# Summing the two rope parts on VectorE instead of GpSimd in an attention and sparse FFN kernel

## The diff under test

The addition of the two rope parts is issued by VectorE, behind its three multiplications and a wait for their end, with the same tiles, widths and semaphores. GpSimd no longer has the steps `q` and `k`; it keeps `qh` and `kh`, the low parts.

```diff
                 e.scalar_tensor_tensor(shape(rb)[lower], raw[upper], sign, table(sin, upper), ALU.mult, ALU.mult).then_inc(free, 1)
+                work.wait_read(e, (kind, i))
+                width = NLIVE if kind == "k" else 2 * OWN
+                here = ra[:, r % 2, 0:width]
+                e.tensor_tensor(here, here, rb[:, r % 2, 0:width], ALU.add).then_inc(roped, 1)
...
-            def rope(kind, i):
-                r = rope_index[kind, i]
-                work.wait_read(e, (kind, i))
-                width = NLIVE if kind == "k" else 2 * OWN
-                here = ra[:, r % 2, 0:width]
-                e.tensor_tensor(here, here, rb[:, r % 2, 0:width], ALU.add).then_inc(roped, 1)
...
-                     "q": lambda p: rope("q", p), "k": lambda g: rope("k", g),
```

## What the kernel has to compute

```python
def _rope(t, pos):
    ang = pos[:, None] * inv_freq[None, :]
    cos, sin = jnp.cos(ang)[None, :, None, :], jnp.sin(ang)[None, :, None, :]
    t1, t2 = t[..., :half], t[..., half:]
    return jnp.concatenate([t1 * cos - t2 * sin, t1 * sin + t2 * cos], axis=-1)
q = _rope((x @ wq).reshape(B, S, 32, 128), pos)
k = _rope((x @ wk).reshape(B, S, 8, 128), pos)
v = (x @ wv).reshape(B, S, 8, 128)
scores = jnp.einsum('bqhgd,bshd->bhgqs', q.reshape(B, S, 8, 4, 128), k) * 128 ** -0.5
scores = jnp.where((j <= i) & (j > i - 128), scores, neg)
out = jnp.einsum('bhgqs,bshd->bqhgd', softmax(scores), v).reshape(B, S, 4096) @ wo
```

## Baseline

| what | us |
|---|---|
| median of 3 runs (lowest to highest) | 484.38 (468.78 to 489.77) |
| the profiled execution, its own time | 470.01 |
| its span on the slowest core, core 7 | 468.2 |
| PE busy | 435.3 (93%) |
| DVE busy | 306.4 (65%) |
| ACT busy | 271.9 (58%) |
| POOL busy | 226.6 (48%) |

### Its profile

One profiled execution on the slowest core, in us unless ns is written; L12 is line 12 of the kernel. 1 busy time (PEld: TensorE's weight loads), 2 busy tenths in 40 slices (PEclk: granted clock), 3 DMA queues, 4 the chain that ended last, 5 costly groups with the idle time before them and its releaser, 6 DMA issues.

```text
span 468.2 us, 7915 instructions; the slowest of 8 cores (463.0 to 468.2 us)
## 1 busy us (share of the span) xinstructions
PE 435.3 (93%) x2743; PEld 350.7 (75%) x2743; DVE 306.4 (65%) x704; ACT 271.9 (58%) x578; POOL 226.6 (48%) x225
## 2 busy tenths in 40 slices
PE   2797999999999999989999999999999998889997
PEld 2694655454477989869789988999899987658885
DVE  3658788877726655475767775867767767575553
ACT  2512666768622245451787777776958758454652
POOL 1611864000000566953765657656785833055781
PEclk9999899999999999999999999999999999999999
DMA  9568400000001686204312343334323112133431
GB/s 245 120 209 279 159 6 0 4 1 1 1 1 45 236 270 228 87 1 136 91 48 79 114 124 109 96 101 145 102 80 90 48 45 56 45 125 120 125 117 45
DMA packets 15235, 46.07 MB, mean 98 GB/s; under 512 B 2012, under 2 KB 4508, under 8 KB 14892
## 3 DMA queue, kind: packets, MB, share of 16 engines
q1 hardware_dynamic: 14844, 44.98, 31.1%
q10 hardware_dynamic: 352, 0.59, 0.5%
HBM read 42.58 MB, written 1.38 MB: 94 GB/s over the span
## 4 chain that ended last, share of the span: by engine, by line
PE 74%; DVE 12%; ACT 5%; issue 5%; DMA 2%; POOL 1%; DVEq 0%; SPq 0%; ACTq 0%
PE bank L492 54%; PE bank L582 4%; PE bank L600 3%; PE bank L559 3%; PE bank L786 3%; DVE a_max L897 2%; DMA x<-in_x 1%; PE bank L585 1%; PE bank L654 1%; PE bank L503 1%; ACT probs L1286 1%; PE bank L488 1%; ACT probs L1279 1%; DMA a_queries<-a_max_low 1%; PE bank L667 1%
## 5 line engine op out<-in xcount | busy, mean ns | idle before, releaser
L1359 POOL TENSOR_TENSOR w_low<-w_raw,w_high 128x256 fp32r<-128x256 f32 x112 | 83.6, 779 | 126.6 <-ACT w_high L1243 96.2
L1381 POOL TENSOR_TENSOR rope_straight<-rope_straight,rope_crossed 128x512 f32<-128x512 f32 (+1 forms) x24 | 32.9, 1371 | 44.8 <-DVE rope_crossed L1021 44.8
L897 DVE TENSOR_REDUCE a_max<-bank 128x1 f32<-128x384 f32 (+2 forms) x80 | 44.9, 629 | 6.7 <-PE bank L564 6.4
L1165 ACT ACTIVATE a_probs<-bank 128x512 f32<-128x512 f32 x72 | 38.6, 600 | 12.6 <-PE bank L582 8.6
L1279 ACT ACTIVATE probs<-probs,exp_bias 128x256 f32<-128x256 f32 x64 | 31.8, 501 | 16.6 <-DVE exp_bias L1041 16.6
L492 PE MATMUL bank<-z_high,w_high 128*128 128x256 f32 (+2 forms) x124 | 38.1, 307 | 0.0
L492 PE MATMUL bank<-z_high,w_low 128*128 128x256 f32 (+2 forms) x124 | 37.2, 300 | 0.0
L492 PE MATMUL bank<-z_low,w_high 128*128 128x256 f32 (+2 forms) x124 | 37.2, 300 | 0.0
L492 PE MATMUL bank<-z_high,b_wq_high 128*128 128x256 f32 x128 | 36.1, 282 | 0.0
L492 PE MATMUL bank<-z_low,b_wq_high 128*128 128x256 f32 x128 | 36.0, 281 | 0.0
L492 PE MATMUL bank<-z_high,b_wq_low 128*128 128x256 f32 x128 | 35.9, 280 | 0.0
(11 more groups left out here) (183 smaller groups left out, 1341.5 us busy)
## 6 DMA issues: line engine op xcount, KB each, us to landing
w_raw<-in_w SPq DMA_DIRECT2D x28, 512.0 KB, 4.8
b_wq_raw<-in_wq_b SPq DMA_DIRECT2D x16, 512.0 KB, 3.6
b_wo_raw<-in_wo_b SPq DMA_DIRECT2D x16, 512.0 KB, 3.6
b_wk_raw<-in_wk_b SPq DMA_DIRECT2D x8, 256.0 KB, 3.1
b_wv_raw<-in_wv_b SPq DMA_DIRECT2D x4, 512.0 KB, 4.3
a_queries<-a_q_part_high SPq DMA_DIRECT2D x8, 192.0 KB, 2.7
a_wq_raw<-in_wq_a SPq DMA_DIRECT2D x1, 1024.0 KB, 10.8
a_wo_raw<-in_wo_a SPq DMA_DIRECT2D x1, 1024.0 KB, 9.4
```

The costliest lines, as they stand in the source:

```text
L897: e.tensor_reduce(mx[:, t % 2, to:to + nh], by_head, AX.X, ALU.max).then_inc(free, 1)
L1165: e.activation(pf[:, (u + half) % 8], found[:, :], ACT.Exp).then_inc(free, 1)
L1359: last = e.tensor_tensor(low[part], raw[part], f32(high[part]), ALU.subtract)
L1381: e.tensor_tensor(here, here, rb[:, r % 2, 0:width], ALU.add).then_inc(roped, 1)
```

## Measured

Change in run time: +1.4%.

| | before | after |
|---|---|---|
| median of the runs (lowest to highest), us | 476.79 (468.78 to 489.77, 4 runs) | 475.63 (474.41 to 476.64, 4 runs) |
| ratio of comparable runs, 95% interval | | 1.0143 (1.0129 to 1.0156) |
| profiled execution: span of the slowest core, us | 468.2 | 473.4 |
| the same execution, mean span of the eight cores, us | 465.4 | 470.7 |

In some executions the cores of one die run at a lower granted clock and take longer; these lift the median of before, the ratio leaves them out, and the experiments compare the mean span of cores 0 to 3 over the five or six executions in which that die kept its clock.

The account below looks back on a forecast made before the run. TensorE was taken to bound the second attention; some 5 us lost in pairs without a key head, on the profiled 470.0 us, gave about 475 us, set to 474 us for possibly quicker VectorE subtractions, range 467 to 481.

Parts of the forecast that it names:

- the base: Whole kernel: the forecast sum starts from the profiled execution's 470.0 us.
- the pairs without a key head: Second attention: seven or eight such query pairs each lose 0.6 us to the later reciprocal, some 5 us.
- quicker subtractions on VectorE: Second attention: VectorE's subtractions may run quicker with GpSimd quiet, taking the sum from about 475 to 474 us.
- the pairs with a key head: Second attention: freeing GpSimd's queue ahead of the query's low part wins about what the later reciprocal costs; counted as nothing.
- The bound: Second attention, 205 to 400 us: TensorE is the bound, its longest waits 4.7 us in nine places, ahead of score matmuls.
- GpSimd's addition was hidden: Last query pair: GpSimd's 1.28 us addition is hidden, as ScalarE, which takes its result, is scaling until 389.85.
- The delay per pair: Pairs without a key head: TensorE waits about 1.55 us instead of 0.75 before scores; some have slack, so 0.6 us each.
- Its price for the addition: VectorE's queue ahead of the reciprocal: the addition takes 0.80 us, half of a 1,024-column subtraction (1593 ns).
- The rival, that delays accumulate to 482 us: All 16 pairs lose about 0.8 us each in a queue without gaps, 482 us; chance of slower by over 2%: 0.18.

## Review

### Why the prediction was right in its mechanism and wrong in its size and its base

**The main cause.** The kernel became 1.4% slower (ratio 1.0143, interval 1.0129 to 1.0156) because the query addition, put right behind VectorE's multiplications, stands ahead of the softmax reciprocal in VectorE's in-order queue. In the last query pair the reciprocal starts 0.6 us later (0.72 us from the start of the last multiplication before, 1.33 us after), and ScalarE's scaling waits for it. Seven of the gaps between the scores of one pair and the next hold no step of a key head; in five of them TensorE now waits 0.67 to 0.94 us for the scaled probabilities, and the seven grew by 4.57 us together. With the query additions put behind the reciprocal, and still on VectorE, the kernel came within 0.9 us of the one before (466.0 against 465.1 us, mean span of four cores), where the change itself cost 5.3 us.

**The step that failed: the base, and the sum on it.** The prediction set its 474 us on the 470.0 us of the profiled execution, a loss of 0.9%. The median that stood beside it, 484.38 us of three runs between 468.78 and 489.77, is 2% above 474 us; so the number, read against the stated time of before, says faster while the text argues slower, and measured against comparable runs the kernel is 1.4% slower. The sum was off too. It took some 5 us for the pairs without a key head, 1 us off for quicker subtractions on VectorE, and nothing else. Measured were 4.57 us in those pairs, 2.66 us more at the opening of the stage and 0.44 us in the gap behind it, for which there was no term, and 1.59 us less in the pairs with a key head, which were put at nothing; the first scores also came 0.6 us earlier. That makes 5.4 us instead of the 4 us forecast. That the measured 475.63 us lies so near 474 is in part luck: the missed terms, +3.1 and -2.2 us, nearly cancel. Of the 6.7 us that the ratio makes of the 469.2 us of a comparable run of before (0.0143 x 469.2), the mean core shows 5.3; the rest was not taken apart.

**The bound, and that GpSimd's addition was hidden: right.** The prediction said that TensorE bounds the stage, that only 4.7 us of waits could be won there, and that GpSimd's 1.28 us addition cost nothing in the last pair since ScalarE was still scaling. With the query additions on VectorE but behind the reciprocal, where one takes 0.66 us, the last pair took the same 10.56 us and the pairs without a key head 76.15 us against 75.53 before: the quicker addition won nothing.

**The delay per pair: the size right, the place wrong.** The prediction counted 0.6 us for seven or eight pairs, some 5 us; measured were 4.57 us in seven. But it had TensorE wait 1.55 instead of 0.75 us ahead of the scores. In the last pair the scores still wait 0.75 us, and 0.71 us are new ahead of the transposes of the probabilities. The transposes wait for the same scaling and come first in TensorE's queue, so they take up the whole delay. Its price for the addition, 0.80 us, was an estimate; 0.69 us was measured.

**The pairs with a key head: counted as nothing, measured as a gain.** The prediction let GpSimd's shorter queue and the later reciprocal cancel. Five such gaps shrank by 1.59 us, and by 2.1 us (65.11 to 62.97) where the reciprocal was not delayed. Moving the key additions alone made the kernel 2.5 us (0.5%) quicker than before.

**The opening of the stage: the term that was left out.** The sum was taken from the steady pairs. At the opening VectorE makes the ropes of two keys and two queries in a row before the first masks, and TensorE, which had not waited there, waits 2.74 us. The scores of the first three pairs came 2.66 us further apart. One of those additions ran 2.51 us instead of 0.69, since a GpSimd subtraction of 2.40 us was under way. With that subtraction moved behind, the addition took 0.69 us and TensorE's wait fell from 2.74 to 0.93 us, but the next addition was held for 2.49 us, and the opening won only 0.7 us (14.38 to 13.71). With the query additions on GpSimd the opening was back at 11.72 us. "VectorE's subtractions may run quicker with GpSimd quiet" was right (1593 to 1272 ns), though no run shows what that was worth in time; the reverse, VectorE's own additions held by GpSimd's remaining work, was not thought of.

**The rival, that delays accumulate to 482 us: wrong.** It had every pair lose 0.8 us since VectorE's queue left no gap. The pairs with a key head gained, and the full 19.2 us of VectorE work, with the query additions behind the reciprocal and the GpSimd subtraction later, cost 0.2 us net of that gain.

### What to carry to other kernels

Price an operation that moves to another in-order engine by what stands behind it in the new queue, not by that engine's busy share (here 65%): look for the first instruction behind it that another engine waits for, and try the moved work after that one. Take the parts of a change one by one; here the same move lost time for the queries and won 0.5% for the keys. Read the opening of a stage apart from its steady part: here the bounding engine ran out of work there and waited 2.74 us.

### What was not expected of the hardware

VectorE's addition and GpSimd's subtraction, each with two inputs in SBUF, hold each other up. Alone the addition of 128x512 takes 0.69 us; beside a subtraction of 2.40 us, begun 0.44 us earlier, it took 2.51 us, and 2.49 us beside one of 2.37 us in another place. The stall shows as VectorE's busy time, not as a wait. On core 1 of the kernel after, five of the 24 additions met a GpSimd subtraction under way; each ended 0.54 to 0.55 us (128x512) or 0.41 to 0.42 us (128x384) after it. GpSimd was held too: its subtraction of 128x512 took 2.36 us instead of 1.28 beside a VectorE subtraction of 1.22 us that started with it. VectorE's multiplications out of PSUM kept their 0.68 to 0.69 us beside GpSimd's work. The Trainium skill, page "SBUF — State Buffer", section "Who interferes with whom", states that a VectorE instruction with two SBUF inputs contends with a GpSimd instruction that reads SBUF, and calls such contention an exclusive lock. The trace agrees: the addition of 2.51 us ended 0.55 us after the subtraction.

The granted TensorE clock fell behind some of the new waits. In the kernel after it fell to about 0.5 on five of the eight cores (0, 2, 3, 6 and 7), right after the 2.74 us wait at the opening. The opening of these cores took 14.96 to 15.23 us instead of 14.38; the next gap gave part or all of that back, and the first three gaps together took 31.81 to 32.25 us against 31.81 on core 1. In the kernel before the clock was 1.00 there on every core, and so it was on cores 0 to 3 with the GpSimd subtraction made later, where that wait is 0.93 us.

On core 0 the clock fell a second time after TensorE had idled 0.94 and 0.76 us in short order. The stretches of that core (length, then busy time of PE, PEld, DVE, ACT and POOL with instruction counts, then the granted clock, DMA share and GB/s):

```profile
285.00:288.00 3.00, 1.62 (x13) 1.45 (x13) 0.04 (x1) 3.00 (x7) 1.94 (x2) 1.00 0.56 175
288.00:300.00 12.00, 12.00 (x74) 11.52 (x73) 10.69 (x25) 7.76 (x19) 7.54 (x5) 0.86 0.20 66
```

From 287.9 to 291.3 us the matmuls start every 0.21 us instead of every 0.12, the lower of its two levels (1.2 instead of 2.4 GHz), and the gap from scores to scores took 14.27 us against 12.76 on core 1. On core 0 it cost 1.5 us in that gap, of which the next gave 0.3 back, and core 0 was the slowest. Core 1 idled as long in both places and kept its clock, so the idling alone does not settle it. Why the clock fell on one core and not on another is open.
